# Two waits leave GpSimd's queue, and its addresses are asked for at the head of a round

## The chip, the cores and the metric

One NeuronCore of one Trainium2 chip runs the whole program; the other cores are idle. The metric is the device time of one execution in microseconds, the median of the runs shown. TensorE (PE) does matrix products and transposes, VectorE (DVE) and ScalarE (ACT) work on tiles in SBUF and PSUM, GpSimd (POOL) works on tiles in SBUF, and SyncE (SP) only issues transfers. Each engine has its own queue, worked off in order; the engines meet through semaphores.

## The reference, cut to what matters

The input x has 2 batches of 4096 tokens with 256 channels. After a layer norm, two branches are added to x.

The first is a scan: `q = xn @ W_up.T`, then twelve steps d = 1, 2, 4, ..., 2048 in which every token is combined with the one d places before it (or with `identity`, where there is none):

```
def _combine(left, right, W):
    q = left.reshape(B, T, LANES, hd); k = right.reshape(B, T, LANES, hd)
    v = ((left + right) @ W).reshape(B, T, LANES, hd)
    att = softmax(einsum('btld,btmd->btlm', q, k) * hd ** -0.5)
    z = einsum('btlm,btmd->btld', att, v)
    z = rms_norm(z) / (1 + lane)
    return left + z
```

There are 4 lanes of 64 channels. `W` is the orthogonal factor of `W_scan_raw`. The branch's output is `(q * v) @ W_proj.T` with `v = xn @ W_v.T`. The second branch is a mixture of experts: 2 shared and 16 routed ones of width 128 with an exact GELU, the best 4 of the routed ones weighted by the router's softmax.

## The kernel before, in words

All is float32. The state of the scan, X, stays in SBUF as 16 chunks of 4 x 128 tokens. A prologue normalises the tokens, forms `W`, the queries and the gates (to about 215 us). Then come 12 x 16 = 192 rounds, one chunk of one scan step each, written as 16 bodies of 12 rounds. The first 15 bodies are one loop on GpSimd; the last is written out with fixed numbers, so that nothing of it depends on a loop register. In the same rounds the experts of one chunk per body are computed, so that TensorE, VectorE and ScalarE share their time between scan and experts. At the end a short stage projects and adds.

The order on each engine is fixed by the program text: each engine has its own `a_round(i, u, last)`, u from 0 to 11, and software pipelining is done by hand. What one chunk n needs:

- SP loads its left neighbours' rows (`left`), which were stored by an earlier step (L716).
- GpSimd forms `both = left + X` (`add_sides`, L806) and `rel`, the differences of the keys of lanes 1 to 3 from lane 0 (`relate`, L815).
- TensorE transposes `both` (L883), ScalarE copies it out (L1033), TensorE multiplies by `w_scan` (`values`, L909).
- VectorE multiplies `left` by `rel` for ScalarE's quarter (`prod_act`) and for its own (`prod`, both L1153), sums its own into `score` (L1175); ScalarE sums the quarter (L1041).
- For two chunks at a time, in odd rounds, VectorE takes the largest score (L1183), subtracts it (`shift`, L1188), ScalarE takes the exponential (L1047), VectorE sums it (L1193), inverts the sum (L1197) and forms the shares (`take_shares`, L1202, `s_exp<-s_exp,s_inv`).
- VectorE weighs the values in PSUM by the shares (`weigh`, L1217), adds lane 0 (`add_first`, L1227), adds two of the three terms (`add_pairs`, L1235) and the third into `z` (`add_lanes`, L1242). TensorE does the fourth tile (L898).
- ScalarE squares z into sums (L1061), GpSimd takes the power -1/2 (`inverse_rms`, L797, `r_rms`), ScalarE scales z by it (L1068), and GpSimd writes `left + z` into X (`new_state`, L823). That frees `left` for SP, which stores X (L693).

VectorE's order in round u is: `weigh(u+1)`, in odd rounds L1183, `add_first(u+1)`, `add_pairs(u+1)`, in odd rounds L1188, `add_lanes(u+1)`, the two products of u+4, the sum of u+4, in odd rounds L1193, then in eight of twelve rounds the gating of two experts (L1250, all odd rounds but round 1), in odd rounds L1197 and L1202.

GpSimd's order in round u is: wait for `prod(u+4)`; `both(u+4)`; a wait of its own; `rel(u+5)`; X(u) after ScalarE's scaling; `r_rms(u+1)` after ScalarE's squares. The wait of its own differs: in odd rounds it is for VectorE's shares of u+2 (`share_ready`), in even rounds for its sum of the scores of u+4 (`score_raw`). "Round u" below is GpSimd's round; X(u) falls in VectorE's `weigh(u+2)` to `add_pairs(u+2)`.

X is addressed by a register: `place_of(n)` gives the chunk, and `pool.snap(place_of(n) * G)` stands ahead of the operation's waits. `stand` is an increment of a semaphore that nobody waits for; it carries the waits that stand before it.

Of the kernel before, what the change touches and what calls it, by code (L numbers as in the profile page):

```python
# [31 lines left out]
G = 4  # L32
# [27 lines left out]
def build(nc, x, w_up, w_v, w_proj, identity, w_scan_raw, shared_up, shared_down, routed_up, routed_down,  # L60
          router_w, out):
    with ExitStack() as ctx:
# [596 lines left out]
        def place_of(n):  # L659


            return (n + ((1 << step_of(n)) >> 1)) & (CHUNKS - 1)
# [20 lines left out]
        with nc.Block() as block:  # L683
# [106 lines left out]
            @block.gpsimd  # L790
            def _(pool):


                def inverse_rms(i, u):

                    pool.wait_ge(sq_done, UNROLL * i + u + 1)
                    pool.tensor_tensor(r_rms[u % 2][:, :], ms[u % 2][:, :], neg_half[:, :], ALU.pow).then_inc(rms_ready, 1)  # L797

                def add_sides(i, u):

                    n = UNROLL * i + u
                    at = pool.snap(place_of(n) * G)
                    pool.wait_ge(left_loaded[u % LEFTS], 16 * BATCH * ((UNROLL // LEFTS) * i + u // LEFTS + 1))
                    pool.wait_ge(both_turned, 2 * n + 2)
                    stand(pool, "pool")
                    pool.tensor_tensor(both[:, :, :], left[u % LEFTS][:, :, :], x_chunk(at), ALU.add).then_inc(both_ready, 1)  # L806

                def relate(i, u):

                    n = UNROLL * i + u  # L810
                    at = pool.snap(place_of(n) * G)
                    x = by_lane(x_chunk(at))
                    wait_past(pool, prod_ready, n)
                    stand(pool, "pool")
                    pool.tensor_tensor(rel[:, :, :, :], x[:, :, 1:LANES, :], x[:, :, 0:1, :].broadcast_to([P, G, MD, HD]),  # L815
                                       ALU.subtract).then_inc(rel_ready, 1)

                def new_state(i, u):
                    n = UNROLL * i + u
                    at = pool.snap(place_of(n) * G)  # L820
                    pool.wait_ge(z_scaled, n + 1)
                    stand(pool, "pool")
                    pool.tensor_tensor(by_lane(x_chunk(at)), by_lane(left[u % LEFTS][:, :, :]),  # L823
                                       z[u % 2][:, :, 0:HD].rearrange("p (g l) d -> p g l d", g=G), ALU.add).then_inc(left_free, 1)

                def a_round(i, u, last):
                    if not last or u + 4 < UNROLL:
                        pool.wait_ge(prod_ready, UNROLL * i + u + 5)
                        add_sides(i, u + 4)
                    if u % 2 and (not last or u + 2 < UNROLL):  # L830
                        pool.wait_ge(share_ready, softmax_of(i, u + 2) + 1)
                    if not u % 2 and (not last or u + 4 < UNROLL):
                        pool.wait_ge(score_raw, UNROLL * i + u + 5)
                    if not last or u + 5 < UNROLL:
                        relate(i, u + 5)
                    if last and u == UNROLL - 1:
                        values_by_state(0, 1)
                    new_state(i, u)
                    if last and u == UNROLL - 2:
                        values_by_state(0, 0)  # L840
                    if not last or u + 1 < UNROLL:
                        inverse_rms(i, u + 1)

                def values_by_state(i, u):

                    n = OUT_UNROLL * i + u
                    if isinstance(i, int) and n == 0:
                        pool.wait_ge(both_copied, 2 * UNROLL * BODIES)
                    if isinstance(i, int) and n == 1:
                        pool.wait_ge(left_free, LEFTS + UNROLL * BODIES - 1)  # L850
                    if not isinstance(i, int) or n >= 2:
                        pool.wait_ge(qv_turned, n - 1)
                    pool.wait_ge(v_loaded[u], 16 * (i + 1))
                    stand(pool, "pool")
                    pool.tensor_tensor(qv[u % 2][:, :, :], v_in[u], X[:, bass.ds(i * (OUT_UNROLL * G) + u * G, G), :], ALU.mult).then_inc(qv_prod, 1)

                pool.sem_inc(left_free, LEFTS)
                for j in range(2):
                    ins = pool.memset(z[j][:, :, HD:HD + 1], (RMS_EPS * HD) ** 0.5)
                ins.then_inc(eps_set, 1)  # L860
                relate(0, 0)
                add_sides(0, 0)
                for u in range(1, 3):
                    add_sides(0, u)
                    relate(0, u)
                inverse_rms(0, 0)
                relate(0, 3)
                add_sides(0, 3)
                relate(0, 4)
                rounds(pool, a_round)  # L870
                out_chunks(pool, 2, lambda i, u, last: values_by_state(i, u))

# [482 lines left out]
```

## Time and profile before

| | us |
|---|---|
| median of 3 runs | 2996.54 (2992.0 to 2999.53) |
| the profiled execution's own time | 2990.62 |
| its span, first to last instruction | 2988.8 |

| engine | busy us | share of the span |
|---|---|---|
| VectorE | 2785.0 | 93% |
| TensorE, matmuls | 2679.7 | 90% |
| ScalarE | 2652.5 | 89% |
| TensorE, weight loads | 2043.8 | 68% |
| GpSimd | 1901.2 | 64% |

The mean granted clock of TensorE was 0.969 of full speed. GpSimd's four operations of a round are `r_rms` (3279 ns in the mean), `both` (2362), `rel` (1816) and X (2183). An engine counts as busy from the start of an instruction to its end, also where the instruction itself is held up; register and semaphore instructions are not counted.

### The profile page before, as it was taken

Reading aid. Unit: us, or ns where it says so; the run is one execution under the profiler, and the core shown is the slowest. Engines: PE = TensorE matmul, PEld = TensorE weight load, DVE = VectorE, ACT = ScalarE, POOL = GpSimd, SP = SyncE. Lnnn points to the kernel's source line nnn. Section 1 sums busy time; section 2 is a strip of 40 time slices with the busy share of each in tenths; the row PEclk is TensorE's granted clock in tenths of the full one; section 3 lists DMA queues with packets and bytes.
Section 4 is the critical chain, followed back from the end, with each engine's and each line's share of the span. In section 5 each row is a group of like instructions: output and inputs, shape, how many; then the busy total and the mean of one; then the engine's idle time right before and its main releaser. Section 6 shows DMA issues by size and latency. Waiting matters only on the chain.

```text
span 2988.8 us, 56010 instructions
## 1 busy us (share of the span) xinstructions
PE 2679.7 (90%) x11580; PEld 2043.8 (68%) x11580; DVE 2785.0 (93%) x2564; ACT 2652.5 (89%) x14922; POOL 1901.2 (64%) x813
## 2 busy tenths in 40 slices
PE   8976899989989899989899899899889898989888
PEld 7854666766767666666667677667667676666667
DVE  6769999999999999999999999999999999999962
ACT  3326999999999999999999999999999999999982
POOL 1014766676667667667766766666666676677654
PEclk9977999999999999999999999999999999999999
DMA  6651334343434434334334343443434344342327
GB/s 224 197 174 56 108 104 130 99 131 94 132 101 120 120 106 126 100 120 115 118 102 138 95 123 113 109 126 99 131 93 135 98 122 118 106 134 64 95 93 267
DMA packets 127745, 361.47 MB, mean 121 GB/s; under 512 B 19441, under 2 KB 23809, under 8 KB 127489
## 3 DMA queue, kind: packets, MB, share of 16 engines
q1 hardware_dynamic: 122368, 341.93, 39.9%
q10 hardware_dynamic: 5120, 17.30, 1.5%
q14 instruction: 240, 1.96, 0.2%
q8 instruction: 17, 0.28, 0.0%
HBM read 216.02 MB, written 143.13 MB: 120 GB/s over the span
## 4 chain that ended last, share of the span: by engine, by line
DVE 43%; PE 18%; issue 18%; ACT 12%; POOL 1%; DVEq 1%; DMA 1%; ACTq 0%; SPq 0%; POOLq 0%
DVE prod L1217 11%; DVE prod L1153 11%; PE ps L931 6%; DVE prod_act L1153 4%; DVE prod L1227 4%; DVE score L1175 4%; ACT z L1068 4%; PE ps L944 4%; PE ps L909 4%; DVE prod L1235 3%; ACT z_sq L1061 3%; ACT prod_act L1041 3%; DVE hidden L1250 3%; PE ps L1016 1%; PE ps L898 1%
## 5 line engine op out<-in xcount | busy, mean ns | idle before, releaser
L797 POOL TENSOR_TENSOR r_rms<-ms,neg_half 128x16 f32<-128x16 f32 x192 | 629.6, 3279 | 363.9 <-ACT z_sq L1061 363.9
L1068 ACT ACTIVATE z<-z,r_rms 128x64 f32<-128x64 f32 x3072 | 753.1, 338 | 5.4 <-POOL r_rms L797 5.4
L1061 ACT ACTIVATE z_sq<-z 128x65 bf16<-128x65 f32 x3072 | 741.1, 255 | 0.0
L909 PE MATMUL ps<-w_scan,both_t 128*128 128x256 f32 x3072 | 699.3, 381 | 0.7 <-ACT both_t L1033 0.7
L1217 DVE TENSOR_TENSOR prod<-ps,s_exp 128x3072 f32<-128x3072 f32 x192 | 644.1, 3355 | 22.5 <-DVE s_exp L1202 7.1
L909 PEld LDWEIGHTS ps<-w_scan,both_t 128*128 128x128 f32 x3072 | 587.3, 191 | 82.1 <-ACT both_t L1033 1.1
L931 PE MATMUL ps<-exp_xt,up_t 128*128 128x512 f32 x1152 | 577.8, 648 | 60.1 <-DVE hidden L1250 34.4
L1061 ACT ACTIVATION_READ_ACCUMULATOR z_sq<-z 128x1 f32 x3072 | 608.3, 198 | 0.0
L1041 ACT ACTIVATE prod_act<-prod_act 128x64 f32<-128x64 f32 x2304 | 553.2, 246 | 37.9 <-DVE prod_act L1153 37.9
L806 POOL TENSOR_TENSOR both<-left,X 128x1024 f32<-128x1024 f32 x192 | 453.5, 2362 | 137.8 <-DVE prod L1153 124.2
L815 POOL TENSOR_TENSOR rel<-X 128x768 f32 (+1 forms) x192 | 348.7, 1816 | 294.0 <-DVE s_exp L1202 222.3
L944 PE MATMUL ps<-down_t,hidden 128*128 128x256 f32 x2304 | 527.1, 382 | 4.1 <-DVE hidden L1250 4.1
L944 PEld LDWEIGHTS ps<-down_t,hidden 128*128 128x128 f32 x2304 | 434.8, 190 | 109.3 <-issue 45.9
L1175 DVE TENSOR_REDUCE score<-prod 128x36 f32<-128x2304 f32 x192 | 490.2, 2553 | 6.6
L1153 DVE TENSOR_TENSOR prod<-left,rel 128x2304 f32<-128x2304 f32 x192 | 492.8, 2567 | 0.0
L823 POOL TENSOR_TENSOR X<-left,z 128x1024 f32 (+1 forms) x192 | 419.1, 2183 | 61.2 <-ACT z L1068 58.3
L931 PEld LDWEIGHTS ps<-exp_xt,up_t 128*128 128x128 f32 x1152 | 226.6, 207 | 321.6 <-issue 238.3
L1041 ACT ACTIVATION_READ_ACCUMULATOR prod_act<-prod_act 128x1 f32 x2304 | 441.3, 192 | 0.0
L883 PE MATMUL ps<-ident,both 128*128 128x128 f32 x1536 | 244.5, 283 | 208.7 <-POOL both L806 203.8
L883 PEld LDWEIGHTS ps<-ident,both 128*128 128x128 f32 x1536 | 185.1, 143 | 287.2 <-issue 233.5
L1033 ACT COPY both_t<-ps 128x512 f32<-128x512 f32 x384 | 220.7, 575 | 76.5 <-PE ps L883 58.9
L898 PE MATMUL ps<-prod,ident 128*128 128x256 f32 x1152 | 283.4, 382 | 5.1 <-DVE prod L1217 5.1
(121 smaller groups left out, 2963.7 us busy)
## 6 DMA issues: line engine op xcount, KB each, us to landing
state<-X SPq DMA_DIRECT2D x384, 256.0 KB, 3.3
left<-state SPq DMA_DIRECT2D x384, 256.0 KB, 3.8
gates<-gate_dram SPq DMA_DIRECT2D x256, 256.0 KB, 4.5
xnt_dram<-xn_t ACTq DMA_DIRECT2D x16, 512.0 KB, 4.9
state<-ident_rows SPq DMA_DIRECT2D x16, 512.0 KB, 4.9
exp_xt<-xnt_dram SPq DMA_DIRECT2D x16, 512.0 KB, 4.6
v_dram<-hidden SPq DMA_DIRECT2D x16, 512.0 KB, 4.5
exp_x<-in_L_attn_x_dram SPq DMA_DIRECT2D x16, 512.0 KB, 5.2
```

What stands on the lines that cost most here:

```text
L797: pool.tensor_tensor(r_rms[u % 2][:, :], ms[u % 2][:, :], neg_half[:, :], ALU.pow).then_inc(rms_ready, 1)
L806: pool.tensor_tensor(both[:, :, :], left[u % LEFTS][:, :, :], x_chunk(at), ALU.add).then_inc(both_ready, 1)
L883: mm = pe.transpose(ps[T_BANK][:, (2 * k + t) * P:(2 * k + t + 1) * P], both[:, 2 * h + t, k * P:(k + 1) * P], ident[:, :])
L909: mm = pe.matmul(ps[V_BANKS[t // 2]][:, (t % 2) * C:(t % 2 + 1) * C], both_t[u % 3][:, k, t * P:(t + 1) * P], w_scan[:, k, :], start=(k == ...
L931: mm = pe.matmul(ps[H[e % 2]][:, :], up_t[:, e, k, :], exp_xt[:, k, :], start=(k == 0), stop=(k == KC - 1))
L944: mm = pe.matmul(ps[Y[t // 2]][:, (t % 2) * C:(t % 2 + 1) * C], hidden_of(e)[:, t * P:(t + 1) * P], down_t[:, e, :], start=(e == 0 and t % ...
L1041: ins = nc.scalar.activation(o, o, ACT.Copy, accum_out=score[:, u % 2, DVE_ROWS + j // MD, 1 + j % MD:2 + j % MD])
L1061: ins = nc.scalar.activation(z_sq[:, j, :], z[u % 2][:, j, :], ACT.Square, scale=(1 + j % LANES) * HD ** -0.5, accum_out=ms[u % 2][:, j:j ...
L1068: ins = nc.scalar.activation(z[u % 2][:, j, 0:HD], z[u % 2][:, j, 0:HD], ACT.Copy, scale=r_rms[u % 2][:, j:j + 1])
L1153: return nc.vector.tensor_tensor(o[:, 0:count * LANES * MD, :].rearrange("p (t l m) d -> p t l m d", t=count, l=LANES), q.broadcast_to([P, ...
L1175: nc.vector.tensor_reduce(score[:, u % 2, 0:DVE_ROWS, 1:LANES], prod[:, 0:DVE_ROWS * MD, :].rearrange("p (a m) d -> p a m d", m=MD), AX_X, ...
L1217: nc.vector.tensor_tensor(mixed[:, :, :, :].rearrange("p t l (m d) -> p t l m d", m=MD), v_lanes[:, :, 1:LANES, :].unsqueeze(2).broadcast_ ...
```

## The change

In GpSimd's `a_round` the wait for the shares in odd rounds and the wait for the sums of the scores in even rounds are taken out, so that `rel(u+5)` stands directly behind `both(u+4)`. The address of each operation is now asked for by `place` at the head of the round and handed in; the snaps inside the three helpers go. The prologue calls keep their order.

```diff
+                def place(i, u):
+                    return pool.snap(place_of(UNROLL * i + u) * G)
+
-                def add_sides(i, u):
+                def add_sides(i, u, at):
                     n = UNROLL * i + u
-                    at = pool.snap(place_of(n) * G)
...
-                def relate(i, u):
+                def relate(i, u, at):
                     n = UNROLL * i + u
-                    at = pool.snap(place_of(n) * G)
...
-                def new_state(i, u):
+                def new_state(i, u, at):
                     n = UNROLL * i + u
-                    at = pool.snap(place_of(n) * G)
...
                 def a_round(i, u, last):
                     if not last or u + 4 < UNROLL:
+                        sides_at = place(i, u + 4)
+                    if not last or u + 5 < UNROLL:
+                        rel_at = place(i, u + 5)
+                    state_at = place(i, u)
+                    if not last or u + 4 < UNROLL:
                         pool.wait_ge(prod_ready, UNROLL * i + u + 5)
-                        add_sides(i, u + 4)
-                    if u % 2 and (not last or u + 2 < UNROLL):
-                        pool.wait_ge(share_ready, softmax_of(i, u + 2) + 1)
-                    if not u % 2 and (not last or u + 4 < UNROLL):
-                        pool.wait_ge(score_raw, UNROLL * i + u + 5)
+                        add_sides(i, u + 4, sides_at)
                     if not last or u + 5 < UNROLL:
-                        relate(i, u + 5)
+                        relate(i, u + 5, rel_at)
                     if last and u == UNROLL - 1:
                         values_by_state(0, 1)
-                    new_state(i, u)
+                    new_state(i, u, state_at)
```

## Rows read from the trace of the kernel before

**Rows 1.** The page, part 1: busy us (share of the span) x instructions, by engine.

```profile
PE 2679.7 (90%) x11580; PEld 2043.8 (68%) x11580; DVE 2785.0 (93%) x2564; ACT 2652.5 (89%) x14922; POOL 1901.2 (64%) x813
```

**Rows 2.** VectorE's groups by shape: xcount | busy us, mean ns | idle before.

```profile
L1235 DVE TENSOR_TENSOR prod<-prod 128x768 f32<-128x768 f32 x192 | 229.0, 1193 | 0.0
```

**Rows 3.** Timeline, last body: start us, length us, engine, line, operation [idle before <-releaser].

```profile
2830.77 1.82 POOL L815 TENSOR_TENSOR rel<-X 128x768 f32<-128x768 f32 x1 [2.11 <-DVE s_exp L1202]
...
2834.87 0.95 DVE L1235 TENSOR_TENSOR prod<-prod 128x768 f32<-128x768 f32 x1
```

**Rows 4.** L1235 alone, stretch of 13 bodies: length, busy us (x instructions), clock, DMA.

```profile
378.00:2538.00 2160.00, 187.09 (x156) 0.98 0.41 115
```

**Rows 5.** Timeline of VectorE, rounds 3 (first row) and 5 of one body.

```profile
1481.20 1.24 DVE L1235 TENSOR_TENSOR prod<-prod 128x768 f32<-128x768 f32 x1
...
1503.64 0.26 DVE L1202 TENSOR_TENSOR s_exp<-s_exp,s_inv 128x96 f32<-128x96 f32 x1
1503.94 3.36 DVE L1217 TENSOR_TENSOR prod<-ps,s_exp 128x3072 f32<-128x3072 f32 x1
...
1508.20 1.24 DVE L1235 TENSOR_TENSOR prod<-prod 128x768 f32<-128x768 f32 x1
```

**Rows 6.** Timeline of GpSimd, round 5 of the same body.

```profile
1499.71 2.35 POOL L806 TENSOR_TENSOR both<-left,X 128x1024 f32<-128x1024 f32 x1 [0.87 <-DVE prod L1153]
1504.67 1.82 POOL L815 TENSOR_TENSOR rel<-X 128x768 f32 x1 [2.60 <-DVE s_exp L1202]
1506.44 2.19 POOL L823 TENSOR_TENSOR X<-left,z 128x1024 f32 x1
```

**Rows 7.** Timeline of VectorE and GpSimd before the first round.

```profile
248.28 1.74 DVE L1188 TENSOR_TENSOR s_exp<-score,s_max 128x128 f32<-128x128 f32 x1
...
248.08 1.79 POOL L815 TENSOR_TENSOR rel<-X 128x768 f32<-128x768 f32 x1
```

**Rows 8.** L815's instructions: engine (POOLq its sequencer), xcount: duration ns min/median/max, first, last start.

```profile
L815 POOLq ALU_OP  x720: 35/35/44, 270.7 to 2749.8; - x180
```

**Rows 9.** Timeline of GpSimd, round 0 of the same body.

```profile
1432.11 2.36 POOL L806 TENSOR_TENSOR both<-left,X 128x1024 f32<-128x1024 f32 x1 [1.48 <-DVE prod L1153]
1434.67 1.81 POOL L815 TENSOR_TENSOR rel<-X 128x768 f32 x1 [0.20 <-issue]
```

**Rows 10.** Timeline of ScalarE, scaling of z in rounds 3 and 5.

```profile
1474.71 3.92 ACT L1068 ACTIVATE z<-z,r_rms 128x64 f32<-128x64 f32 x16
...
1501.61 3.93 ACT L1068 ACTIVATE z<-z,r_rms 128x64 f32<-128x64 f32 x16
```

**Rows 11.** Timeline of GpSimd and VectorE, round 4 of the same body.

```profile
1487.15 2.35 POOL L806 TENSOR_TENSOR both<-left,X 128x1024 f32<-128x1024 f32 x1 [0.87 <-DVE prod L1153]
1490.24 1.81 POOL L815 TENSOR_TENSOR rel<-X 128x768 f32 x1 [0.74 <-DVE score L1175]
...
1494.00 1.00 DVE L1235 TENSOR_TENSOR prod<-prod 128x768 f32<-128x768 f32 x1
```

**Rows 12.** Timeline of VectorE, GpSimd and ScalarE, round 1 of the same body.

```profile
1447.77 0.26 DVE L1202 TENSOR_TENSOR s_exp<-s_exp,s_inv 128x96 f32<-128x96 f32 x1
...
1452.33 2.31 DVE L1235 TENSOR_TENSOR prod<-prod 128x768 f32<-128x768 f32 x1
...
1444.84 2.36 POOL L806 TENSOR_TENSOR both<-left,X 128x1024 f32<-128x1024 f32 x1
...
1451.65 2.18 POOL L823 TENSOR_TENSOR X<-left,z 128x1024 f32 x1 [1.03 <-ACT z L1068]
...
1447.06 3.93 ACT L1068 ACTIVATE z<-z,r_rms 128x64 f32<-128x64 f32 x16
```

**Rows 13.** Timeline of TensorE after round 1.

```profile
1456.01 1.46 PE L898 MATMUL ps<-prod,ident 128*128 128x256 f32 x6
```

**Rows 14.** ScalarE's groups, 380 to 2704 us: busy us, mean ns | idle before, its causes.

```profile
L1041 ACT ACTIVATE prod_act<-prod_act 128x64 f32<-128x64 f32 x2016 | 484.1, 246 | 21.2 <-DVE prod_act L1153 21.2
...
L1033 ACT COPY both_t<-ps 128x512 f32<-128x512 f32 x336 | 193.1, 575 | 49.2 <-PE ps L883 31.7 <-issue 17.5
```

More of the change, by code:

```diff
@@ L860, in _ @@
                 ins.then_inc(eps_set, 1)
-                relate(0, 0)
-                add_sides(0, 0)
+                relate(0, 0, place(0, 0))
+                add_sides(0, 0, place(0, 0))
                 for u in range(1, 3):
-                    add_sides(0, u)
-                    relate(0, u)
+                    add_sides(0, u, place(0, u))
+                    relate(0, u, place(0, u))
                 inverse_rms(0, 0)
-                relate(0, 3)
-                add_sides(0, 3)
-                relate(0, 4)
+                relate(0, 3, place(0, 3))
+                add_sides(0, 3, place(0, 3))
+                relate(0, 4, place(0, 4))
                 rounds(pool, a_round)
```

## The prediction, made before the result was known

> **What bounds the kernel now.** I read the page's busy shares first: VectorE is busy 93% of the span, ahead of TensorE and ScalarE, and GpSimd only 64% [rows 1]. GpSimd alone can therefore not set the time; the question is what it does to VectorE. So I went next to VectorE's groups by shape. One stands out: the addition of L1235 (`add_pairs`, 128x768, both inputs in SBUF) takes 1193 ns in the mean [rows 2], while one that runs undisturbed takes 0.95 us [rows 3]. Over its 192 calls that is 229.0 - 192 x 0.95 = 46.6 us lost inside instructions that look busy. A stretch of 13 bodies of 12 rounds confirms it: 187.09 us for 156 calls, so 187.09 - 156 x 0.95 = 38.9 us, or 3.0 us a body [rows 4].
>
> The timeline shows who takes it. In round 5 of one body, L1235 starts at 1508.20 and lasts 1.24 us; GpSimd's update of X (L823) runs from 1506.44 to 1508.63 [rows 5, 6]. L1235 is inside it for 0.43 us and is 0.29 us too long. The prologue shows the same for L1188: started at 248.28, while `rel` ran from 248.08 to 249.87, it lasted 1.74 us instead of some 0.28, and it ended 0.15 us after `rel` [rows 7]. So a VectorE operation with two SBUF inputs that meets a GpSimd tensor operation waits for that one operation's end, and loses the overlap less 0.14 us. L1217 (`weigh`), which reads PSUM and SBUF, runs under all of `rel` and takes its 3.36 us [rows 5, 6].
>
> That is what the two waits in question do today: they put `rel` under `weigh`. The price is that in an odd round `rel` starts 1.03 us after the shares began (1504.67 against 1503.64), X comes right behind it, and X's end reaches into L1235 [rows 5, 6].
>
> **The change, part by part.**
>
> *Early addresses.* I cost them at nothing, because I expect no instruction to move. In the kernel of now the address is already asked for ahead of the waits (L811, L820), yet the sequencer's register instructions carry the line of the operation that uses it, as the 720 at L815 do [rows 8]. They are worked out at the use, and handing the value in from further up leaves that as it is. `rel` does not need them early either: in round 0 `both` runs from 1432.11 to 1434.47 and `rel` starts at 1434.67, 0.20 us behind it, with its eight register instructions between the wait for the scores and its own start, thus worked off while `both` still ran [rows 9]. With no wait between, they start 2 us earlier still. If they did move, the operations whose address now comes after a wait would gain; that is rival C.
>
> *`rel` behind `both`.* No instruction is added; two waits go. The new start is the end of `both`, less the 0.04 us by which queued GpSimd operations overlap (X starts at 1506.44, `rel` ends at 1506.49) [rows 6]. In round 5: `both` 1499.71 + 2.35 = 1502.06, `rel` from 1502.02 to 1503.84. Then X waits for ScalarE alone: its scaling of z ends at 1501.61 + 3.93 = 1505.54 [rows 10], so X starts near 1505.75 and ends near 1507.93, before L1235's 1508.20. The 0.29 us go.
>
> Against it stands the share operation L1202, `s_exp<-s_exp,s_inv`, two SBUF inputs: it wants to start at 1503.64 and now meets `rel` for 0.20 us; by the rows it loses 0.20 - 0.14 = 0.06 us [rows 5, 7]. The last body is a trial of most of this: there `rel` starts at 2830.77 and X ends, behind it, just ahead of L1235 (2830.77 + 1.82 - 0.04 + 2.19 = 2834.74 against 2834.87, with X's time from round 5), and L1235 takes 0.95 us [rows 3, 6].
>
> The Trainium skill bears on this loss (SBUF — State Buffer, section "Who interferes with whom"): the port pair that VectorE and GpSimd share is an exclusive lock, taken by whichever starts first for its whole instruction. The trace agrees for L1188 and L1235 [rows 5 to 7]. Taken at its word, L1202 would lose all 0.20 us, which would leave 1.16 - 5 x 0.20 - 0.07 + 0.10 = 0.19 us a body, 3 us in all; the rows' 0.14 us of start-up before the inputs are needed make it the 0.06 us that I use.
>
> Sum over the rounds of a body (odd rounds make shares):
> - Rounds 3, 5, 7, 9: L1235 gets back 4 x 0.29 = 1.16 us. In round 3 the address of X is still formed after ScalarE's signal, with 0.66 us from signal to start as in round 1: the scaling ends at 1474.71 + 3.92 = 1478.63, X would run from 1479.29 to 1481.47 and meet L1235 (1481.20, and 0.06 us later by then) for 0.21 us [rows 5, 10]: 0.07 us less.
> - Rounds 3, 5, 7, 9, 11: L1202 loses 5 x 0.06 = 0.30 us.
> - Rounds 4 and 8, without a share operation: X now ends 0.05 us too late for L1235 (1.00 us) [rows 11], and comes half a microsecond earlier: 2 x 0.05 = 0.10 us back. The other even rounds have no loss to give back.
> - Round 1 has no gating, so the shares come 1.2 us earlier than elsewhere. `both` ends at 1444.84 + 2.36 = 1447.20, `rel` would end at 1448.98, and L1202 wants to start at 1447.77: 1.21 - 0.14 = 1.07 us lost. But L1235 there takes 2.31 us because it waits for X, and X waits for ScalarE (1447.06 + 3.93 = 1450.99, then 0.66 us of address) [rows 12]. X ends at 1453.83 as before, so L1235 ends where it did: the loss replaces part of 1.36 us of waiting. Cost nothing; 1.07 us a body, 16 us in all, if that cover were gone. TensorE's next use of the late product (L898, 1456.01) is over 3 us behind [rows 13].
>
> X also frees its row buffer and SP's store half a microsecond earlier in those rounds; SP's queue gets its work sooner and nothing that it has to do grows.
>
> Per body 1.16 - 0.07 - 0.30 + 0.10 = 0.89 us; 15 bodies run these rounds in the loop, and the last has no loss to give back: 15 x 0.89 = 13 us. The unknown is L1202's loss. From below it is nothing (a gain is excluded: it takes its undisturbed 0.26 us today [rows 5]), if the 0.14 us is longer there: 0.89 + 0.30 = 1.19 us a body, 18 us. From above it is the full 0.20 us: 3 us. I take 0.06 us, the value by the nearest rows.
>
> The profiled execution took 2990.62 us, 2.0 us of it outside its 2988.8 us span, and lies 5.9 us under the median of the runs. 2990.6 - 13 = 2977.6 on its own time; on the median 2996.5 - 13 = 2983.5, so 2984.
>
> **Rivals.**
>
> *A: the gain is given back (2996).* In round 1 VectorE waits at L1235 for an X that ScalarE releases. If ScalarE were never waiting for VectorE in between, a VectorE that is 0.89 us ahead would just wait 0.89 us longer there, once a body. For it: ScalarE is 89% busy. Against it: in the scan ScalarE waited 21.2 us for VectorE's products and 49.2 us for the turned sums that follow from them, 5 us a body [rows 14]; so it follows VectorE and would come earlier too. L1202 losing all 0.20 us ends here as well (2994).
>
> *B: slower, because `rel` comes late behind `both` and holds up the shares (2997 to 3049).* The place is L1202 in five odd rounds. If the register instructions were not hidden and `rel` started as long after `both` as in round 4 now (1490.24 against 1489.50, 0.74 us), it would end at 1504.62 and L1202 would lose 0.98 - 0.14 = 0.84 us; 5 x 0.84 less 1.19 is 3.0 us a body, and in round 1 L1202 would lose 1.99 - 0.14 = 1.85 us, 0.5 us more than the wait it replaces: 15 x 3.5 = 53 us, 3049. It decides from the point where L1202 loses (1.16 - 0.07 + 0.10) / 5 = 0.24 us, that is from a `rel` 0.18 us later than I reckon. For it: the margin is that thin. Against it: round 0, where the registers are hidden [rows 9], and X, which follows `rel` without a gap [rows 6].
>
> *C: the addresses do move (2969).* Then in round 0 `both` (1432.11, with its registers after the wait) comes some 0.5 us earlier, and so does X in round 1, which ends L1235's long wait: 0.5 to 1 us a body more, 15 x 1 = 15 us beyond the forecast. For it: the waits come first and the registers last today. Against it: they already do so with the address asked for first [rows 8].
>
> **How the numbers follow.** Forecast 0.60, A 0.20, B 0.10, C 0.10. About 0.3%, or 9 us, is what a measurement here can tell from no change. Of the forecast's 0.60, 0.50 lies past 9 us and 0.10 within (L1202 between 0.06 and 0.20 us). Faster: 0.50 + 0.10 (C) = 0.60; same: 0.10 + 0.20 = 0.30; slower: 0.10. The forecast's own range by its bounds is 2978 to 2994; with C's lower part, A and the start of B, 2970 to 3000.
>
> **What would show it.** L1235's mean falls from 1193 ns to some 1020: 1.19 us of the sum and round 1's 1.07 us, which turn into L1202's wait, are 2.26 us a body, and 15 x 2.26 us over 192 calls are 177 ns. L1202 loses 0.06 us in five odd rounds of six and about 1.1 us in round 1. `rel` waits for nothing named, `both` keeps its start, and the register instructions still carry the line of the operation that uses them. The forecast is wrong if L1235 in rounds 5, 7 and 9 is still over 1 us, if L1202 loses more than 0.2 us outside round 1, or if ScalarE's waits shrink by as much as VectorE gains.

## The result: a quarter of a per cent faster, half of the forecast gain

The changed kernel takes 2988.55 us in the median of 10 runs (2983.96 to 2995.32); the kernel before took 2997.25 us in the 10 runs beside it. The ratio is 0.9977, with a 95% interval of 0.9968 to 0.9985: 0.23%, or 6.9 us of 2997 (4.5 to 9.6). The medians lie 8.7 us apart. The time lies in the stated range and on the forecast's side, and the interval tells it from no change, but the gain is about half of the 13 us, and under the 0.3% that the prediction took for the least that can be told.

The profiled execution took 2983.96 us (span 2982.1), 6.7 us less than that of before. Line numbers on VectorE, ScalarE and TensorE are one higher than before. First the page's part 1, which answers to [rows 1], then groups of VectorE and GpSimd, of which the first answers to [rows 2] (the columns are the same, with the causes of the idle time):

```profile
PE 2683.6 (90%) x11580; PEld 2048.3 (69%) x11580; DVE 2780.8 (93%) x2564; ACT 2656.6 (89%) x14922; POOL 1924.9 (65%) x813
```

```profile
L1236 DVE TENSOR_TENSOR prod<-prod 128x768 f32<-128x768 f32 x192 | 204.3, 1064 | 0.0
...
L1203 DVE TENSOR_TENSOR s_exp<-s_exp,s_inv 128x96 f32<-128x96 f32 x97 | 51.3, 528 | 3.3
...
L823 POOL TENSOR_TENSOR X<-left,z 128x1024 f32 (+1 forms) x192 | 418.7, 2181 | 305.8 <-ACT z L1069 299.0 <-issue 3.8
L816 POOL TENSOR_TENSOR rel<-X 128x768 f32 (+1 forms) x192 | 349.7, 1821 | 13.5 <-DVE prod L1154 13.5
```

VectorE is 4.2 us less busy. The pair sum (L1236, before L1235) fell from 1193 to 1064 ns, where the forecast expected 1020. Most of what is missing lies in round 1, where L1236 takes 1.93 us in the mean of fourteen bodies instead of 2.67: 0.74 us less, where the forecast took off 1.07. `rel` waits for nothing any more in the rounds (the 13.5 us are two calls ahead of them), and GpSimd's idle time now stands ahead of X, where it waits for ScalarE's `z`.

Round 5 of one body, VectorE and GpSimd (start, length), answers to [rows 5, 6]:

```profile
1000.76 0.33 DVE L1203 TENSOR_TENSOR s_exp<-s_exp,s_inv 128x96 f32<-128x96 f32 x1
1001.13 3.36 DVE L1218 TENSOR_TENSOR prod<-ps,s_exp 128x3072 f32<-128x3072 f32 x1
...
1005.39 0.95 DVE L1236 TENSOR_TENSOR prod<-prod 128x768 f32<-128x768 f32 x1
...
996.83 2.37 POOL L808 TENSOR_TENSOR both<-left,X 128x1024 f32<-128x1024 f32 x1 [0.87 <-DVE prod L1154]
999.15 1.82 POOL L816 TENSOR_TENSOR rel<-X 128x768 f32 x1
1002.89 2.18 POOL L823 TENSOR_TENSOR X<-left,z 128x1024 f32 x1 [1.91 <-ACT z L1069]
```

Here every term is as forecast. X ends at 1005.07, ahead of L1236, which takes its undisturbed 0.95 us. `rel` ends at 1000.97 and covers 0.21 us of the share operation, which takes 0.33 us instead of 0.26: it loses 0.07. By the Trainium skill (SBUF — State Buffer, section "Who interferes with whom") taken at its word it would have lost all 0.21; the trace keeps the 0.14 us that the forecast subtracted.

Round 1 of the same body answers to [rows 12]:

```profile
945.00 1.32 DVE L1203 TENSOR_TENSOR s_exp<-s_exp,s_inv 128x96 f32<-128x96 f32 x1
...
950.62 1.32 DVE L1236 TENSOR_TENSOR prod<-prod 128x768 f32<-128x768 f32 x1
...
944.39 1.81 POOL L816 TENSOR_TENSOR rel<-X 128x768 f32 x1
948.95 2.18 POOL L823 TENSOR_TENSOR X<-left,z 128x1024 f32 x1 [2.74 <-ACT z L1069]
...
944.35 3.94 ACT L1069 ACTIVATE z<-z,r_rms 128x64 f32<-128x64 f32 x16
```

The share operation loses 1.32 - 0.26 = 1.06 us of a 1.20 us overlap (945.00 to 946.20), and L1236 still ends after X, at 951.94. X starts 0.66 us behind ScalarE's end (948.29), as before: the address is still worked out there. The register instructions of `rel` still carry the line of use, 720 as in [rows 8]:

```profile
L816 POOLq ALU_OP  x720: 35/35/44, 266.1 to 2733.9; - x180
```

Where the time of a body went is seen when its rounds are measured one by one. A round is the time from the end of one chunk's products on VectorE to the next; each number below is the mean of the second to fifteenth body in the profiled execution. Rounds 0, 2 and 6 take 13.35 us in both kernels and are left out.

| round | before | after | change | forecast |
|---|---|---|---|---|
| 1 | 15.07 | 15.20 | +0.13 | 0 |
| 3 | 14.45 | 14.31 | -0.14 | -0.16 |
| 4 | 12.56 | 12.52 | -0.04 | -0.05 |
| 5 | 14.45 | 14.26 | -0.19 | -0.23 |
| 7 | 14.45 | 14.22 | -0.23 | -0.23 |
| 8 | 12.57 | 12.52 | -0.05 | -0.05 |
| 9 | 14.45 | 14.29 | -0.16 | -0.23 |
| 10 | 13.35 | 13.47 | +0.12 | 0 |
| 11 | 14.62 | 14.61 | -0.01 | +0.06 |
| body | 166.02 | 165.43 | -0.59 | -0.89 |

Rounds 3, 4, 7 and 8 came out as forecast, within 0.02 us. Rounds 1 and 10 grew, and rounds 5 and 9 gained less than round 7. The bodies are not alike. In some of them TensorE's granted clock falls to half (from 2.4 to 1.2 GHz) for a short stretch in round 0. The next two views show the changed kernel: TensorE in round 0 of a body with such a stretch (two rows) and of one without (two rows), with start, length and idle time before; then rounds 0 and 1 of the same two bodies, with length, busy time of TensorE, its weight loads, VectorE, ScalarE and GpSimd, the granted clock, DMA share and GB/s:

```profile
765.52 0.66 PE L884 MATMUL ps<-ident,both 128*128 128x128 f32 x4 [0.79 <-POOL both L808]
768.16 5.40 PE L932 MATMUL ps<-exp_xt,up_t 128*128 128x512 f32 x8 [1.99 <-ACT hidden L1086]
...
931.84 0.65 PE L884 MATMUL ps<-ident,both 128*128 128x128 f32 x4 [0.83 <-POOL both L808]
934.02 3.70 PE L932 MATMUL ps<-exp_xt,up_t 128*128 128x512 f32 x8 [1.53 <-ACT hidden L1086]
```

```profile
762.14:775.48 13.34, 10.56 (x36) 6.42 (x36) 13.31 (x10) 12.60 (x65) 9.28 (x5) 0.87 0.30 84
775.48:791.23 15.75, 15.75 (x71) 12.37 (x70) 15.45 (x10) 15.75 (x97) 10.02 (x5) 1.00 0.42 132
928.45:941.80 13.35, 10.99 (x46) 7.70 (x45) 13.31 (x11) 13.32 (x65) 9.47 (x4) 1.00 0.31 87
941.80:956.39 14.59, 13.80 (x61) 10.38 (x60) 14.29 (x10) 14.59 (x94) 10.03 (x5) 1.00 0.43 129
```

In both, TensorE sat idle twice in round 0. In the first body the clock then fell (0.87 over the round), the eight matmuls of L932 took 5.40 instead of 3.70 us, and round 1 took 15.75 instead of 14.59 us. Nine of fourteen bodies before have the drop in round 0 and seven after. Bodies without it take 165.59 us before and 164.78 after, 0.81 apart; bodies with it take 166.26 and 166.09, 0.17 apart. This correlation made the first theory: the clock takes the missing third. Its rivals: the change is simply worth less than reckoned, or ScalarE gives part of it back in round 1 without any drop (rival A).

### The profile page after: what moved, and what is told of

Its sections match the earlier page's. It is cut to its first block, busy times and chain, and to the rows that moved or that the text cites. A ratio compares the mean times of both kernels' runs of the same rounds, so it can differ in the third digit from the quotient of the medians.

```text
span 2982.1 us, 55920 instructions
## 1 busy us (share of the span) xinstructions
PE 2683.6 (90%) x11580; PEld 2048.3 (69%) x11580; DVE 2780.8 (93%) x2564; ACT 2656.6 (89%) x14922; POOL 1924.9 (65%) x813
## 4 chain that ended last, share of the span: by engine, by line
DVE 52%; issue 20%; PE 17%; ACT 2%; POOL 1%; DVEq 1%; DMA 1%; SPq 0%; POOLq 0%; ACTq 0%
DVE prod L1218 14%; DVE prod L1154 13%; DVE score L1176 5%; DVE prod_act L1154 5%; DVE prod L1228 5%; PE ps L932 4%; PE ps L945 4%; PE ps L910 4%; DVE hidden L1251 3%; DVE prod L1236 3%; PE ps L899 1%; PE ps L1017 1%; DVE s_exp L1203 1%; PE ps L892 1%; DVE s_sum L1194 1%
## 5 line engine op out<-in xcount | busy, mean ns | idle before, releaser
L797 POOL TENSOR_TENSOR r_rms<-ms,neg_half 128x16 f32<-128x16 f32 x192 | 656.0, 3417 | 425.4 <-ACT z_sq L1062 425.4
L932 PE MATMUL ps<-exp_xt,up_t 128*128 128x512 f32 x1152 | 587.2, 657 | 57.1 <-DVE hidden L1251 29.3
L1062 ACT ACTIVATION_READ_ACCUMULATOR z_sq<-z 128x1 f32 x3072 | 638.3, 208 | 0.0
L932 PEld LDWEIGHTS ps<-exp_xt,up_t 128*128 128x128 f32 x1152 | 230.3, 210 | 323.8 <-issue 244.2
L1042 ACT ACTIVATION_READ_ACCUMULATOR prod_act<-prod_act 128x1 f32 x2304 | 449.6, 195 | 0.0
L816 POOL TENSOR_TENSOR rel<-X 128x768 f32 (+1 forms) x192 | 349.7, 1821 | 13.5 <-DVE prod L1154 13.5
```

The costliest lines, as they stand in the source:

```text
L932: mm = pe.matmul(ps[H[e % 2]][:, :], up_t[:, e, k, :], exp_xt[:, k, :], start=(k == 0), stop=(k == KC - 1))
L1042: ins = nc.scalar.activation(o, o, ACT.Copy, accum_out=score[:, u % 2, DVE_ROWS + j // MD, 1 + j % MD:2 + j % MD])
L1062: ins = nc.scalar.activation(z_sq[:, j, :], z[u % 2][:, j, :], ACT.Square, scale=(1 + j % LANES) * HD ** -0.5, accum_out=ms[u % 2][:, j:j ...
```

## Experiments

**One wait at a time.** The kernel before without the odd rounds' wait, and without the even rounds' wait:

```diff
-                    if u % 2 and (not last or u + 2 < UNROLL):
-                        pool.wait_ge(share_ready, softmax_of(i, u + 2) + 1)
```

> Of the change only the wait for the shares in odd rounds is taken out; the wait for the sums of the scores in even rounds stays. Theory 1 (what moves the time is where X meets the second addition L1235, less what the shares lose to rel): all but the 2 x 0.05 us of rounds 4 and 8 remain, so about 0.1 us a body or 1.5 us less gain than the full change: 5 to 9 us faster than before. Theory 2 (the early rel of even rounds matters as much): at most half of the change's gain.

```diff
-                    if not u % 2 and (not last or u + 4 < UNROLL):
-                        pool.wait_ge(score_raw, UNROLL * i + u + 5)
```

> Only the wait for the sums of the scores in even rounds is taken out. Theory 1: 2 x 0.05 us a body, 1.5 us in all, not to be told from no change; L1235 keeps its 1.24 us in rounds 3, 5, 7 and 9. Theory 2: 4 us or more faster.

Measured: 0.9985 (0.9973 to 0.9996) and 0.9995 (0.9986 to 1.0004). The odd rounds carry about 4.5 us (1 to 8), just under the 5 to 9 of theory 1 and over the half that theory 2 allows: the times alone do not decide. The traces do. Without the odd rounds' wait, rounds 3, 5, 7 and 9 take 14.30, 14.26, 14.22 and 14.27 us, as in the changed kernel, while rounds 4 and 8 keep 12.57 and 12.58. Without the even rounds' wait, the pair sum keeps its 1.24 to 1.26 us in rounds 3, 5, 7 and 9, and rounds 4 and 8 take 12.53 us against 12.56 and 12.57. The even rounds' 1.5 us by the times cannot be told from nothing. Together the two make 6 of the 6.9 us; within intervals this wide nothing is seen of the moved addresses.

**How much `rel` costs the shares by its place.** The kernel after with the wait for the scores in every round, so that `rel` starts 0.73 us behind `both` and no longer directly:

```diff
+                    if not last or u + 4 < UNROLL:
+                        pool.wait_ge(score_raw, UNROLL * i + u + 5)
```

> The kernel after with one wait put back in every round: GpSimd's key differences also wait for VectorE's sum of the scores, so that they start later behind the sum of both sides and reach further into the share operation. By the forecast's reading of the rows (the two engines exclude each other on two-input operations, and an operation on VectorE loses the overlap less 0.14 us), the share operation loses some 0.8 us in rounds 3, 5, 7, 9 and 11 instead of 0.06, 3.5 us a body, and the run takes 2989 + 53 = 3042 us, 3030 at least. If instead the key differences cost VectorE nothing wherever they lie (the shares lose little whatever the overlap), the run stays within 4 us of the kernel after, 2985 to 2993.

Measured: 3025.5 us, ratio 1.0114 (1.0099 to 1.0128), 1.4% above the kernel after. Round 5 and the share operation's group:

```profile
1013.65 1.08 DVE L1205 TENSOR_TENSOR s_exp<-s_exp,s_inv 128x96 f32<-128x96 f32 x1
...
1012.80 1.81 POOL L816 TENSOR_TENSOR rel<-X 128x768 f32 x1 [0.73 <-DVE score L1178]
```

```profile
L1205 DVE TENSOR_TENSOR s_exp<-s_exp,s_inv 128x96 f32<-128x96 f32 x97 | 92.4, 953 | 3.3
```

`rel` ends at 1014.61 and covers 0.96 us; the operation loses 1.08 - 0.26 = 0.82, the overlap less 0.14 again. That is rival B's mechanism and its price for one round. The total fell short of 3042 us, and of the 3030 named as the least, because round 1 became shorter: 14.55 us in the mean instead of 15.20 (14.31 instead of 14.74 in the bodies without a drop of the clock in round 0). There the share operation, at 3.20 us into the round, gets ahead of `rel` (3.37) and loses nothing, but that alone does not shorten the round, as the next run shows: the pair sum goes on waiting for X. What changed is X: it ends 9.30 us into the round instead of 9.94, because with VectorE later in every odd round ScalarE's signal comes earlier against it. The same link, in the other direction, costs the changed kernel part of its gain, as shown further down. So the change is faster than before only because `rel` stands directly behind `both`.

**Round 1's loss.** The kernel after with the wait for the shares put back in round 1 alone:

```diff
+                    if u == 1:
+                        pool.wait_ge(share_ready, softmax_of(i, u + 2) + 1)
```

> The kernel after with the wait for VectorE's shares put back in round 1 alone, so that the key differences come behind the share operation there. By the forecast, what the share operation loses in round 1 (1.07 us a body) only replaces part of VectorE's wait for the state add: the share operation there falls back from 1.32 us to 0.26, the pair sum grows from 1.9 to some 2.7 us and ends where it did, and the run takes the same as the kernel after, 2986 to 2991. If the loss is on the path after all, the run takes up to 1.07 us a body less, 16 us: 2973, and over 5 us less at least.

Measured: 2986.57 us, ratio 0.9983 (0.9972 to 0.9993), no different from the kernel after. Round 1 of one body:

```profile
782.80 0.26 DVE L1205 TENSOR_TENSOR s_exp<-s_exp,s_inv 128x96 f32<-128x96 f32 x1
...
787.35 2.62 DVE L1238 TENSOR_TENSOR prod<-prod 128x768 f32<-128x768 f32 x1
...
786.97 2.18 POOL L823 TENSOR_TENSOR X<-left,z 128x1024 f32 x1 [1.31 <-ACT z L1071]
```

The loss of 1.06 us went back into the pair sum, 2.62 us long, because X holds it until 789.15. (In bodies in which `both` itself came late, the share operation met `both` instead; its mean in round 1 is 0.63 us.) The cover that the forecast named is real.

**Addresses that are really early.** The kernel after with the addresses of places 0 to 4 of a body computed by instructions at the head of round 0; X in rounds 0 to 4 and `both` in round 0 use them:

```diff
+                def early(i, u):
+                    at = place_of(UNROLL * i + u) * (G * C)
...
+                    return pool.snap(nc.lower_val(at, engines=[mybir.EngineType.Pool]), min_val=0, max_val=(CHUNKS - 1) * G * C)
...
+                    if u == 0:
+                        head.update({k: early(i, k) for k in range(5)})
```

> The kernel after with the addresses of five places really computed early, at the head of the body's round 0, so that only one register instruction is left between the wait and the sum of both sides of place 4, and between ScalarE's signal and the state add in rounds 0 to 3. If the 0.66 us from ScalarE's signal to the state add in round 1 is register work on the path, as the third rival of the forecast has it, the state add there comes 0.3 to 0.5 us earlier, VectorE's wait for it shrinks by as much, and the run takes 6 to 12 us less than the kernel after: 2977 to 2983. If that time is the passage of the signal and no register work, or if ScalarE then holds the round, the run stays within 3 us of the kernel after, 2986 to 2991.

Measured: 2979.65 us, ratio 0.9955 (0.9940 to 0.9971): 9 us under the kernel after by the medians, 6.6 by the ratios. X of round 1 in one body:

```profile
1275.71 3.92 ACT L1082 ACTIVATE z<-z,r_rms 128x64 f32<-128x64 f32 x16
...
1279.88 2.18 POOL L834 TENSOR_TENSOR X<-left,z 128x1024 f32 x1 [2.42 <-ACT z L1082]
```

ScalarE ends at 1279.63 and X starts 0.25 us later, not 0.66. Rival C's mechanism is real; the change as written does not set it off. In the mean, round 1 is 0.28 us shorter than after and round 3 0.08, 0.36 us a body where rival C reckoned 0.5 to 1.

**The clock, first try.** Matmuls that nobody reads, ahead of the turned sums of rounds 0, 3 and 7, in both kernels:

```diff
+                def keep_busy(i, u, count):
+                    pe.wait_ge(both_copied, 2 * (UNROLL * i + u))
+                    for _ in range(count):
+                        pe.matmul(ps[T_BANK][:, 0:C], ident[:, :], w_scan[:, 0, :], start=True, stop=True)
...
+                    if u in (0, 3, 7):
+                        keep_busy(i, u + 4, {0: 3, 3: 13, 7: 13}[u])
```

> The kernel before, with matmuls on constants whose result nobody reads put into TensorE's idle time: 13 of 128x256 ahead of the turn of both in rounds 3 and 7, 3 in round 0. Clock theory (round 1 takes 14.5 us where TensorE keeps its full clock in round 0 and 15.1 to 15.7 us where the granted clock halves there): fewer drops of the clock, bodies nearer to the 165.5 us of those without a drop, so up to 9 us faster than before. Rival (ScalarE and VectorE alone set these rounds): no change, or slower by what the added matmuls delay.

> The changed kernel with the same matmuls in the same places. Clock theory (of the forecast 0.89 us a body the drops of TensorE's clock, which fall differently in the two kernels, ate a third): bodies near 164.6 us, 15 x 0.89 = 13 us faster than the kernel before with the same matmuls. Rival (ScalarE's pace gives the gain back in round 1): the distance between the two filled kernels stays at the 7 to 9 us of the unfilled ones, and round 1 keeps its 15.2 us in the mean whatever the clock.

Measured: 1.0361 (1.0343 to 1.0379) and 1.0371 (1.0350 to 1.0392). A miss: the stretches were put one round too early. TensorE in round 3, and GpSimd's `both` beside it:

```profile
1000.25 3.62 PE L910 MATMUL ps<-w_scan,both_t 128*128 128x256 f32 x16
1003.71 5.78 PE L918 MATMUL ps<-w_scan,ident 128*128 128x256 f32 x26
1009.32 0.60 PE L884 MATMUL ps<-ident,both 128*128 128x128 f32 x4
...
1000.51 2.36 POOL L808 TENSOR_TENSOR both<-left,X 128x1024 f32<-128x1024 f32 x1 [0.87 <-DVE prod L1161]
```

`both` was ready at 1002.87, and TensorE was at work until then; the filler held up the turned sums by 5.6 us. Rounds 4 and 8 grew from 12.5 us to 15.1 and 14.7 in the median. Nothing follows for the clock.

**The clock, second try.** The long idle time of TensorE lies ahead of the turned sums of rounds 4 and 8 (3.33 us there) and on both sides of them in round 0:

```diff
+                def keep_busy(bank, count):
+                    for _ in range(count):
+                        pe.matmul(ps[bank][:, 0:C], ident[:, :], w_scan[:, 0, :], start=True, stop=True)
...
+                    if u in (0, 4, 8) and (not last or u + 4 < UNROLL):
+                        pe.wait_ge(both_copied, 2 * (UNROLL * i + u + 4))
+                        keep_busy(T_BANK, 7 if u else 1)
                     if not last or u + 4 < UNROLL:
                         turn(i, u + 4, 0)
+                    if u == 0:
+                        pe.wait_ge(part_ready, i + 1)
+                        keep_busy(Y[0], 3)
```

> The kernel before with idle stretches of TensorE filled by matmuls that nobody reads: one ahead of the turned sums in round 0 and three behind them, seven ahead of the turned sums in rounds 4 and 8, all in the time in which TensorE waits for the sum of both sides or for the copied values. If the drops of TensorE's granted clock are what lengthens round 1 in 9 of 14 bodies (166.3 us a body with a drop in round 0, 165.6 without), the drops in rounds 0, 4 and 8 go, and the run takes some 6 us less than the kernel before, 2991. If the drops only accompany a lateness of ScalarE that has another cause, the run stays within 3 us of the kernel before, 2994 to 3000. If the added matmuls delay the turned sums, it is slower than before.

> The kernel after with the same added matmuls. If the clock drops took the missing third of the gain (166.1 us a body with a drop in round 0, 164.8 without), the run takes some 9 us less than the kernel after, 2979, and lies 0.87 us a body, 13 us, under the filled kernel before, as forecast for the change. If the drops are only a symptom, it stays within 3 us of the kernel after, 2985 to 2992, and 7 us from the filled kernel before. If the added matmuls delay the turned sums, it is slower than the kernel after.

Measured: 1.0094 (1.0079 to 1.0110) and 1.0057 (1.0043 to 1.0071), slower than both kernels. The fillers fit (the turned sums wait 0.22 us instead of 3.33), and no drop is left in rounds 0, 4 and 8. But most bodies now have one in round 5, and many one in round 9. Rounds 5 and 6 of one body of the filled kernel after (length, busy times, granted clock):

```profile
1007.52:1021.73 14.21, 11.21 (x40) 7.22 (x39) 13.95 (x11) 11.78 (x72) 9.74 (x4) 0.88 0.36 110
1021.73:1036.47 14.74, 14.74 (x67) 11.46 (x65) 13.78 (x10) 14.71 (x80) 9.56 (x5) 1.00 0.43 126
```

A drop in round 5 lengthens round 6 from 13.35 to 14.74 us; in the changed kernel as it is, the drops of that length in rounds 4 and 8 lengthen nothing. What a drop costs depends on where it falls. As a test of the forecast it is a miss, since the drops moved instead of going; it shows what one can cost.

**The clock, third try.** The stretches in rounds 4 and 8 are left alone and only round 0 is filled, in both kernels and in the one with early addresses:

```diff
                     if u == 0:
                         token_values(i)
+                        pe.wait_ge(both_copied, 2 * (UNROLL * i + u + 4))
+                        keep_busy(T_BANK, 1)
                     if not last or u + 4 < UNROLL:
                         turn(i, u + 4, 0)
+                    if u == 0:
+                        pe.wait_ge(part_ready, i + 1)
+                        keep_busy(Y[0], 3)
```

> The kernel after with added matmuls in round 0 alone: one ahead of the turned sums and three behind them, in the 2.4 us in which TensorE waits there. The idle stretches of rounds 3 to 4 and 7 to 8 stay, and with them the clock drops in rounds 4 and 8, which lengthen no round of VectorE. If the drop in round 0 is what lengthens round 1 (15.6 us in bodies with it, 14.7 without), and it does not come back elsewhere, the run takes 7 bodies by 0.9 to 1.3 us, 6 to 9 us, less than the kernel after: 2979 to 2983. If the drop moves to rounds 5 or 9, as it did where all three stretches were filled, the run is 5 to 20 us slower than the kernel after. If round 1 is lengthened by something else, it is within 3 us.

> The kernel before with the same added matmuls in round 0 alone. If the forecast's 0.89 us a body is there and only the clock drops hide it, the drop in round 0 goes here too, the usual body takes 165.5 to 165.7 us (the kernel before's bodies without that drop) against 164.8 in the kernel after with the added matmuls: 0.8 to 0.9 us between the usual bodies of the two; by time some 6 us less than the kernel before, 2985. If the change itself is worth only the 0.58 us a body that was measured, the usual bodies lie 0.5 to 0.6 us apart, which means 165.3 to 165.4 us here. If the drop moves to a costly round here, the run is slower than the kernel before and nothing follows.

> The kernel with addresses really computed early in round 0 and the added matmuls of round 0 together. If both gains hold and add up: 2979.7 less 6 to 9 us, 2971 to 2974. If the drop of the clock only moves: 2985 to 3000. If neither: within 3 us of the kernel with early addresses alone, 2977 to 2983.

Measured: 2979.1 us, 0.9962 (0.9948 to 0.9975); 2987.5 us, 0.9984 (0.9976 to 0.9993); and, with early addresses, 2971.94 us, 0.9935 (0.9924 to 0.9947). The last lies in the 2971 to 2974 of two gains that add up. None of the three has a drop in round 0 in any of the fourteen bodies. TensorE in round 0 of the filled kernel after, and rounds 0 and 1 of one body there and in the filled kernel before:

```profile
763.00 0.59 PE L953 MATMUL ps<-w_scan,ident 128*128 128x256 f32 x2
763.93 0.66 PE L884 MATMUL ps<-ident,both 128*128 128x128 f32 x4 [0.34 <-POOL both L808]
764.43 1.53 PE L953 MATMUL ps<-w_scan,ident 128*128 128x256 f32 x6
766.40 3.70 PE L932 MATMUL ps<-exp_xt,up_t 128*128 128x512 f32 x8 [0.45 <-ACT hidden L1095]
```

```profile
760.62:773.96 13.34, 12.55 (x53) 8.94 (x52) 13.31 (x10) 13.31 (x65) 9.26 (x4) 1.00 0.31 88
773.96:788.73 14.77, 14.20 (x63) 10.73 (x62) 14.47 (x11) 14.77 (x95) 10.01 (x5) 1.00 0.44 132
```

```profile
766.53:779.88 13.35, 12.82 (x54) 9.17 (x53) 13.31 (x11) 13.32 (x65) 9.52 (x4) 1.00 0.35 95
779.88:794.42 14.54, 13.72 (x60) 10.30 (x60) 14.25 (x10) 14.54 (x93) 10.06 (x5) 1.00 0.45 134
```

With the two idle gaps of round 0 filled, L932 (L931 in the kernel before) takes 3.70 us in all fourteen bodies, and round 1 falls, in the median, from 15.14 to 14.54 us in the kernel before and from 15.30 to 14.79 in the kernel after. So the drop does lengthen round 1. The usual body (median) takes 165.51 us in the filled kernel before and 164.77 in the filled kernel after: 0.74 apart, between what the two theories expected (0.8 to 0.9, and 0.5 to 0.6). Round by round it is -0.15 (round 3), -0.06 (4), -0.24 (5), -0.24 (7), -0.06 (8), -0.24 (9), together -0.99, and +0.25 in round 1. By the mean the two lie 0.44 apart, 6.6 us in 15 bodies, which is also what their ratios say (0.22%): four bodies of the filled kernel after still have longer drops in rounds 4 and 8, which lengthen rounds 5 and 9, and one of the four has a drop in round 1 as well, behind which round 2 takes 15.98 us instead of 13.35.

The +0.25 us needs no drop: it is rival A, in part. In the filled kernels ScalarE's last wait for another engine in a body is in round 9, where its second copy waits for the turned sums. That copy starts 12.46 us into round 9 in both filled kernels (medians of thirteen bodies). TensorE, which releases it, works without a pause from the first experts of that round (3.97 us into it), ahead of the pair sum in which VectorE gains. From the copy on, ScalarE waits for no other engine (but for 0.05 us in round 11, in the mean, in the filled kernel before) until the end of its scaling in round 1 of the next body: 49.8 us in the filled kernel before and 49.9 in the filled kernel after, with 1.2 us ahead of the second copy of round 11 for which the profile names no engine. So ScalarE does not follow the 0.24 us that VectorE gains in round 9. Its scaling ends 6.44 us into round 1 before and 6.69 after, X comes as much later, and round 1 gives back what round 9 gained. This is read from the traces; no run changes this link alone. In one body of the filled kernel before round 9 begins at 1220.65 and round 1 of the next body at 1276.43, in one of the filled kernel after at 1216.12 and 1271.65. VectorE's products, which end round 9, and ScalarE's copy and scaling there:

```profile
1232.56 2.54 DVE L1162 TENSOR_TENSOR prod<-left,rel 128x2304 f32<-128x2304 f32 x1
...
1233.11 0.58 ACT L1042 COPY both_t<-ps 128x512 f32<-128x512 f32 x1 [0.90 <-PE ps L883]
...
1278.91 3.92 ACT L1077 ACTIVATE z<-z,r_rms 128x64 f32<-128x64 f32 x16
```

```profile
1227.76 2.57 DVE L1163 TENSOR_TENSOR prod<-left,rel 128x2304 f32<-128x2304 f32 x1
...
1228.58 0.59 ACT L1043 COPY both_t<-ps 128x512 f32<-128x512 f32 x1 [0.85 <-PE ps L884]
...
1274.43 3.92 ACT L1078 ACTIVATE z<-z,r_rms 128x64 f32<-128x64 f32 x16
```

The copy starts 12.46 us into round 9 in both, while the products end 14.45 and 14.21 us into it.

ScalarE's waits between 380 and 2704 us in the changed kernel answer to [rows 14]:

```profile
L1042 ACT ACTIVATE prod_act<-prod_act 128x64 f32<-128x64 f32 x2016 | 485.6, 250 | 12.0 <-DVE prod_act L1154 12.0
...
L1034 ACT COPY both_t<-ps 128x512 f32<-128x512 f32 x337 | 196.0, 582 | 44.4 <-PE ps L884 27.3 <-issue 16.8
```

They fell from 70.4 to 56.4 us, 1 us a body. That decides nothing by itself: ScalarE's work is nearly the same (160.3 us a body before, 160.6 after), so in a shorter body it waits less, whichever engine leads.

## Why the prediction was right, and where not

- *`rel` behind `both`, X out of L1235's way*: right. L1236 takes 0.95 us in round 5, and rounds 3, 4, 7 and 8 gained 0.14, 0.04, 0.23 and 0.05 us against 0.16, 0.05, 0.23 and 0.05. Round 3's smaller share, from the late address, is there too.
- *L1202's loss of 0.06 us*: right, 0.07, and the rule behind it (overlap less 0.14 us) held at 0.21, 0.96 and 1.20 us. In round 11 the loss cost nothing: `weigh` starts at 4.95 us into the round in both kernels, while the shares end at 4.46 and 4.53. That the 0.14 us are a start-up before the inputs are needed, as the prediction words it, no run shows.
- *Round 1's loss is covered by the wait for X*: right as far as VectorE's own loss goes.
- *Early addresses cost and bring nothing*: right: the register instructions still carry the line of use, and X starts 0.66 us behind ScalarE as before. The kernel with really early addresses shows what they would have brought.
- *X in round 1 ends "as before"*: this step failed. The prediction put the cost of round 1 at nothing, with ScalarE's signal at the same place against VectorE's round; it cost 0.13 us a body in the kernels as they are, 0.25 where no drop falls in round 0. In the mean of fourteen bodies X ends 9.94 us into round 1 and no longer at 9.82. By the sum VectorE comes 0.95 us earlier through rounds 3 to 9 (0.89 and the 0.06 of round 11), and ScalarE does not follow the last part of it, the 0.24 us of round 9. Rival A was dismissed on the ground that ScalarE had waited 5 us a body. Those waits stand in rounds 2 to 9 and, without a named engine, in round 11; from the turned sums of round 9 to the end of round 1's scaling its only wait for another engine is the one that the clock drop makes (0.4 us a body, gone where round 0 is filled). The prediction's own sign for rival A, that ScalarE's waits shrink by as much as VectorE gains, came true, but it would for any gain that makes the body shorter.
- *Every body alike*: the sum took one body and multiplied by 15. The clock drops differ by body. After the change, drops in round 9 of two bodies lengthen round 10 to 14.16 us (0.12 a body in the mean), and longer drops in rounds 4 and 8 lengthen rounds 5 and 9 (0.11). 0.95 - 0.13 - 0.12 - 0.11 = 0.59, the measured gain of a body (round 11's 0.06 us did not come). That a drop lengthens the round behind it is shown by filling; why the drops fall where they do in one kernel and not in the other stays open.
- *Rival B's price*: in round 1 `rel`, started 0.74 us late, would by the prediction's own rows start at 1447.94, behind the share operation's 1447.77, so the 1.85 us put there had no ground. What is left is 15 x 3.0 = 45 us; the late `rel` cost 34 (1.14% of before). A slip on which nothing rests: 2990.62 - 2988.8 is 1.8 us, not 2.0.

That the time still lies in the stated range is in part luck. The range was drawn for L1202's loss, which came out as reckoned; it happened to be wide enough for two terms that it was not drawn for, round 1 and the clock drops.

By this profile the loop's gain is 15 x 0.59 = 9 us, the upper part of what the runs' ratio says (4.5 to 9.6). The two profiled executions lie only 6.7 us apart: the changed one is 2.9 us ahead where the loop's rounds begin, but a drop of the clock in round 1 of its last body, which the other has not, goes with 3.9 us more in that body, and the end stage takes 1.3 us more.

## What to carry to other kernels

When an engine is made earlier in a loop, look for its partner's last wait in the loop: what is gained behind that wait is handed back where the engine next waits for the partner. The partner's total waiting time says nothing about it. Check the clock of TensorE body by body before multiplying one body's gain: four cheap matmuls around the idle gap whose drop is costly took 0.15% off the changed kernel, and with two more gaps filled it became 0.8% slower. A value handed in from further up is computed further up only if the trace shows its register instructions there.

The best version found is the changed kernel with really early addresses and the four added matmuls in round 0: 2971.94 us, 0.9935 of before.

## What the runs showed of the hardware

Drops of TensorE's clock to half followed idle time, and filling the gaps of rounds 0, 4 and 8 did not remove them but moved them, mostly to rounds 5 and 9, where a short one cost VectorE 0.5 to 1.5 us and a longer one up to 2.5; filling round 0 alone, with 2.1 us of matmuls, left them in rounds 4 and 8, where the short ones cost nothing. GpSimd needs 0.66 us from ScalarE's signal to X's start with the address computed there and 0.25 us with it ready. A VectorE operation with two inputs in SBUF that met GpSimd's `rel` lost the overlap less 0.14 us at three lengths of overlap (0.21, 0.96 and 1.20 us).
